# A five-layer graph network: attention scores as product columns, index columns copied ahead of a wait, and an output closed in four pieces

## What was changed

The weights of the attention layers move into a tile WG of 104 columns: 96 of the layer and 8 that VectorE fills once, near the start, with the weights times the two attention vectors, summed by head. One product so gives the rows and both scores; VectorE only copies them. Between layers the division is done by group, ahead of each group's transpose, which now reads ACC, and the bias and the relu are applied by ScalarE as it copies the transposed group. The index columns for the first gathers of each attention layer and of L1 are copied before VectorE waits for the stored table. After the last layer, division, bias, relu and the addition into X run over pieces of 16, 16, 16 and 1 blocks, and each piece has its own store. `nc.scalar.activation(..., Relu, bias=...)` takes one bias per partition, from BCOL.

```diff
@@ -132,10 +132,11 @@
         iota_col = sb("iota_col", [P, 1])
         ident = sb("ident", [P, P])
         ones = sb("ones", [P, P])
-        WTS = sb("WTS", [D, 14, D])
+        WTS = sb("WTS", [D, 11, D])
+        WG = sb("WG", [D, LAYERS, WT + HEADS])
         WE = sb("WE", [P, P // DE, D])
         ROWS = sb("ROWS", [P, 7 + 4 * LAYERS, D])
-        BCOL = sb("BCOL", [D, 3])
+        BCOL = sb("BCOL", [D, 3 + LAYERS - 1])
         DD = sb("DD", [P, NBP, HEADS])
         DDP = sb("DDP", [P, NBP, PARTS, HEADS], bf16)
         dinv = sb("dinv", [P, NBP])
...
         for l in range(LAYERS):
-            PLAN += [(f"gat{l}", "scores"), (f"attend{l}", "attend")]
+            PLAN += [(f"gat{l}", "dense"), (f"attend{l}", "attend")]
 
 
 
         STORED = [16] + [16 + 16 * NG * (n + 1) for n in range(LAYERS)]
 
         AHEAD = 3
+        PIECES = [(0, 16), (16, 16), (32, FULL - 32), (FULL, 1)]
+        assert FULL + 1 == NB
         FLIP_AT, PRODUCT_AT = 11, 16
         LATE_FLIP_AT, LATE_PRODUCT_AT = 18, 22
 
...
-            sp.dma_start(WTS[:, W_GAT:W_GAT + LAYERS, :], L3_W.rearrange("l a b -> a l b")).then_inc(weights_in, 16)
+            sp.dma_start(WG[:, :, 0:D], L3_W.rearrange("l a b -> a l b")).then_inc(weights_in, 16)
...
             sp.wait_ge(rel_rows_stored, 16)
-            sp.wait_ge(result_ready, 1)
-            sp.dma_start(out[0:FULL * P, :].rearrange("(b p) d -> p b d", p=P), X[:, 0:FULL, :]).then_inc(out_done, 16)
+            for n, (at, count) in enumerate(PIECES[:-1]):
+                sp.wait_ge(result_ready, n + 1)
+                sp.dma_start(out[at * P:(at + count) * P, :].rearrange("(b p) d -> p b d", p=P),
+                             X[:, at:at + count, :]).then_inc(out_done, 16)
+            sp.wait_ge(result_ready, len(PIECES))
             sp.dma_start(out[FULL * P:N, :], X[0:REST, FULL, :]).then_inc(out_done, 16)
-            sp.wait_ge(out_done, 32)
+            sp.wait_ge(out_done, 16 * len(PIECES))
...
-            def lift(t):
+            def lift(t, bias=None):
+
+                how = {} if bias is None else {"bias": BCOL[:, bias:bias + 1]}
 
                 def copy(g, half):
                     act.wait_ge(SEM["flipped"], g + (t.base["flipped"] + 1))
 
                     act.wait_ge(SEM["made"], g + (t.base["made"] - 1))
-                    nc.scalar.activation(zT[0:D, half, :], psA[0:D, :], ACT.Copy).then_inc(SEM["lifted"], 1)
+                    nc.scalar.activation(zT[0:D, half, :], psA[0:D, :], ACT.Copy if bias is None else ACT.Relu, **how)\
+                      .then_inc(SEM["lifted"], 1)
                 in_pairs(copy)
...
             for l in range(LAYERS):
-                lift(Stage(f"gat{l}"))
+                lift(Stage(f"gat{l}"), bias=2 + l if l else None)
...
-            def dense_stage(t, z, w):
+            def dense_stage(t, z, weights, width=D):
 
                 def product(g, half):
                     pe.wait_ge(SEM["lifted"], g + (t.base["lifted"] + 1))
 
                     pe.wait_ge(SEM["taken"], g + (t.base["taken"] - 1))
                     for q in range(Q):
-                        last = nc.tensor.matmul((psD, psC)[half][:, q * D:(q + 1) * D],
-                                                zT[0:D, half, q * P:(q + 1) * P], WTS[:, w, :], start=True, stop=True)
+                        last = nc.tensor.matmul((psD, psC)[half][:, q * width:(q + 1) * width],
+                                                zT[0:D, half, q * P:(q + 1) * P], weights, start=True, stop=True)
                     last.then_inc(SEM["made"], 1)
...
-                dense_stage(Stage(f"gat{l}"), H, W_GAT + l)
+                dense_stage(Stage(f"gat{l}"), ACC if l else H, WG[:, l, :], WT + HEADS)
...
             dve.wait_ge(x_in, 32)
-            dve.wait_ge(const_in, 14 * 16)
+            dve.wait_ge(const_in, 15 * 16)
+            dve.wait_ge(weights_in, (8 + P // DE) * 16)
+            for l in range(LAYERS):
+                for n, r in enumerate((R_ASRC, R_ADST)):
+                    link(v.tensor_tensor(SB[0:D, 0:D], WG[:, l, 0:D], ROWS[0:D, r + l, :], ALU.mult))
+                    link(v.tensor_reduce(WG[:, l, D + n * HEADS:D + (n + 1) * HEADS],
+                                         SB[0:D, 0:D].rearrange("p (h c) -> p h c", h=HEADS), AX.X, ALU.add))
             normalise()
...
-            def take(t, use, banks=(psD, psC), prepare=None):
+            def take(t, use, banks=(psD, psC), prepare=None, width=D):
 
 
                 def use_group(g, half):
                     dve.wait_ge(SEM["made"], g + (t.base["made"] + 1))
-                    use(g, banks[half][:, 0:Q * D].rearrange("p (b d) -> p b d", b=Q)).then_inc(SEM["taken"], 1)
+                    use(g, banks[half][:, 0:Q * width].rearrange("p (b d) -> p b d", b=Q)).then_inc(SEM["taken"], 1)
...
+            t1 = Stage("L1")
+
+            def sources(six, half):
+
+                v.tensor_copy(NOW[:, half, 0:SIX * U], cols_now[:, ds(SIX * U * six, SIX * U)]).then_inc(SEM["idx_ready"], 1)
+
             link(v.tensor_tensor(ACCF, H[:, :, :], over_blocks(row(R_BE)), ALU.add))
             v.memset(plan[:, 7:8], 0.0).then_inc(table_ready, 1)
+            dve.wait_ge(cols_in, 16)
+            sources(0, 0)
+            sources(1, 1)
             dve.wait_ge(table_stored, STORED[0])
             link(v.tensor_copy(ACCF, H[:, :, :]))
             v.tensor_scalar(REL_neg[1], REL[:, 0:TILES], -1.0, None, ALU.mult).then_inc(rel_ready, 1)
...
-            dve.wait_ge(cols_in, 16)
-            sources(0, 0)
-            sources(1, 1)
             add_product(0, 0, 0, 0)
...
                 def attend_to(g, p):
 
-                    part = ds(Q * g, Q)
-                    by_head = [H[:, part, :], HOT_flat[:, 0:Q * D].rearrange("p (b d) -> p b d", b=Q)]
-
-                    dve.wait_ge(SEM["taken"], g + score.base["taken"])
-                    v.tensor_copy(ACC[:, part, 0:D], p)
-                    for n, r in enumerate((R_ASRC, R_ADST)):
-                        last = v.tensor_tensor(by_head[n], p, row(r + l).broadcast_to([P, Q, D]), ALU.mult)
-                    last.then_inc(SEM["scored"], 1)
-                    dve.wait_ge(SEM["scored"], g + (score.base["scored"] + 1))
-                    for n, to in enumerate((ACC[:, part, D:WT], DD[:, part, :])):
-                        last = v.tensor_reduce(to, by_head[n].rearrange("p b (h c) -> p b h c", h=HEADS), AX.X, ALU.add)
-                    return last
-                take(score, attend_to)
-
+                    part = slice(Q * g, Q * g + Q)
+                    v.tensor_copy(ACC[:, part, :], p[:, :, 0:WT])
+                    return v.tensor_copy(DD[:, part, :], p[:, :, WT:WT + HEADS])
+
+                def divide(g):
+
+                    part = ACC[:, Q * g:Q * g + Q, 0:D].rearrange("p b (h c) -> p b h c", h=HEADS)
+                    by = ACC[:, Q * g:Q * g + Q, D:WT].unsqueeze(3).broadcast_to([P, Q, HEADS, C])
+                    return v.tensor_tensor(part, part, by, ALU.mult)
+
+                take(score, attend_to, prepare=divide if l else None, width=WT + HEADS)
+
+                t = Stage(f"attend{l}")
+
+                def sources(it, half):
+
+                    v.tensor_copy(NOW[:, half, 0:BT], IDX[:, ds(2 * BT * it + BT * half, BT)])\
+                     .then_inc(SEM["idx_ready"], 1)
+                for half in range(2):
+                    sources(0, half)
                 for s in range(PARTS):
                     link(v.tensor_copy(DDP[:, :, s, :], DD[:, :, :]))
                     if s < PARTS - 1:
@@ -1874,12 +1895,6 @@
 
                 v.tensor_scalar(REL_neg[1], REL[:, 0:TILES], -1.0, None, ALU.mult).then_inc(rel_ready, 1)
 
-                def sources(it, half):
-
-                    v.tensor_copy(NOW[:, half, 0:BT], IDX[:, ds(2 * BT * it + BT * half, BT)])\
-                     .then_inc(SEM["idx_ready"], 1)
-                for half in range(2):
-                    sources(0, half)
                 link(v.memset(ACC[:, :, :], 0.0))
 
                 link(v.memset(lone[:, :], -BIG))
...
                 dve.wait_ge(SEM["acc_step"], t.end["acc_step"])
                 link(v.tensor_scalar(ACC[:, :, D:WT], ACC[:, :, D:WT], 1e-16, None, ALU.add))
                 link(v.reciprocal(ACC[:, :, D:WT], ACC[:, :, D:WT]))
+            for at, n in PIECES:
+                piece = slice(at, at + n)
                 for h in range(HEADS):
-                    part = ACC[:, :, h * C:(h + 1) * C]
-                    link(v.tensor_tensor(part, part, ACC[:, :, D + h:D + h + 1].broadcast_to([P, NBP, C]), ALU.mult))
-                link(v.tensor_tensor(ACCF, ACCF, over_blocks(row(R_GATB + l)), ALU.add))
-                if l < LAYERS - 1:
-                    link(v.tensor_scalar(H[:, :, :], ACCF, 0.0, None, ALU.max))
-            v.scalar_tensor_tensor(X[:, :, :], ACCF, 0.0, X[:, :, :], ALU.max, ALU.add).then_inc(result_ready, 1)
+                    part = ACC[:, piece, h * C:(h + 1) * C]
```

(22 more changed lines are left out.)

## The computation

```python
# L1:  msg = relu(x[src] + edge_attr @ We + be);  aggr = segment_sum(msg, dst)
# L3, three times:
h = (x @ W[l]).reshape(N, H, C)
alpha_s = einsum('nhc,hc->nh', h, a_src[l])
alpha_d = einsum('nhc,hc->nh', h, a_dst[l])
e = leaky_relu(alpha_s[src] + alpha_d[dst], 0.2)
ex = exp(e - segment_max(e, dst)[dst])
alpha = ex / (segment_sum(ex, dst)[dst] + 1e-16)
out = segment_sum(h[src] * alpha, dst).reshape(N, H * C) + b[l]
x = relu(out)
# at the end:  out = x_before_L3 + x
```

## The kernel as it stood

| what | value |
|---|---|
| time, median of 3 runs | 12354.43 us (12354.32 to 12355.26) |
| profiled execution, its own time and span | 12329.05 us, span 12327.0 us |
| busy: PE, PEld, DVE, ACT, POOL | 49%, 43%, 41%, 33%, 64% |
| gathers from the attention table and from L1's table | 4980 and 1612 |
| last accumulation of the first attention layer ends, division begins | 7931.9, 7933.7 us |
| first transpose of the second `gat` stage; last of its score sums ends | 7948.1, 7986.9 us |
| VectorE's distance between groups there | 2.63 us |
| granted TensorE clock in 7948 to 7956, 7956 to 7965, 7965 to 7976, 7976 to 7987 us | 0.50, 0.88, 0.50, 0.81 |
| four transposes; four products of 96 columns, at clock 0.50 | 1.06; 1.99 us |
| the same at the high clock | 0.60; 1.10 us |
| scores' tensor operations on a group, each | 0.55 us |
| last store: X ready, end of the span | 12316.0, 12327.0 us |

### One profiled run, no edit

One profiled execution on the slowest core, in us unless ns is written; L12 is line 12 of the kernel. 1 busy time (PEld: TensorE's weight loads), 2 busy tenths in 40 slices (PEclk: granted clock), 3 DMA queues, 4 the chain that ended last, 5 costly groups with the idle time before them and its releaser, 6 DMA issues.

```text
span 12327.0 us, 135596 instructions
## 1 busy us (share of the span) xinstructions
PE 6088.9 (49%) x36060; PEld 5310.7 (43%) x36060; DVE 5089.2 (41%) x15885; ACT 4118.9 (33%) x10791; POOL 7913.0 (64%) x8254
## 2 busy tenths in 40 slices
PE   0389721445555567997444434434344443444443
PEld 0288611334444446876333333433333343333333
DVE  8555300032222224223444444544444454444445
ACT  0299300034444441101333333333333323333332
POOL 2877777567777750001777777577777757777775
PEclk8555765766666667998555555555555555555555
DMA  9144521222222224886222222222222222222222
GB/s 284 37 103 103 143 59 39 55 53 53 53 53 53 53 49 134 249 255 182 67 67 67 69 67 67 59 64 69 67 68 68 67 54 69 69 67 67 69 67 59
DMA packets 1052978, 1046.24 MB, mean 85 GB/s; under 512 B 641674, under 2 KB 758198, under 8 KB 1051984
## 3 DMA queue, kind: packets, MB, share of 16 engines
q1 hardware_dynamic: 704688, 614.67, 17.2%
q0 software_dynamic: 263776, 336.86, 13.4%
q10 hardware_dynamic: 83808, 86.39, 2.1%
HBM read 938.74 MB, written 100.17 MB: 84 GB/s over the span
## 4 chain that ended last, share of the span: by engine, by line
POOL 61%; issue 21%; PE 11%; DVE 5%; DMA 1%; ACT 1%; DVEq 0%; POOLq 0%; SPq 0%; ACTq 0%; PEldq 0%
POOL sb_HG L586 48%; POOL edge_counts L639 13%; PE sums L1038 4%; PE sums L951 1%; PE psA L1038 1%; PE psB L1038 1%; PE psD L1038 1%; PE psC L1038 1%; DVE sb_HG L1322 1%; DVE sb_ACC L2050 1%; DVE sb_HG L1323 0%; PE psD L935 0%; DMA edge_counts<-sb_HG 0%; PE psB L927 0%; DMA sb_HG<-attention_table,sb_NOW 0%
## 5 line engine op out<-in xcount | busy, mean ns | idle before, releaser
L586 POOL DMA_INDIRECT sb_HG<-attention_table,sb_NOW x4980 | 4727.4, 949 | 2993.5 <-issue 1513.3
L951 PE MATMUL sums<-sb_HG 128*128 128x100 f32 x9984 | 2064.3, 398 | 443.7 <-ACT sb_HG L711 426.9
L951 PEld LDWEIGHTS sums<-sb_HG 128*128 128x128 f32 x9984 | 2031.4, 312 | 453.7 <-ACT sb_HG L711 435.9
L639 POOL DMA_INDIRECT edge_counts<-sb_HG x1625 | 1634.0, 1006 | 697.7 <-issue 490.0
L707 ACT ACTIVATE sb_H<-sb_iota_row,sb_H 128x128 f32<-128x128 f32 x6656 | 2029.2, 388 | 138.1 <-PE sums L951 65.6
L586 POOL DMA_INDIRECT sb_HG<-feature_table,sb_NOW x1612 | 1523.0, 945 | 643.2 <-issue 491.0
L2050 DVE TENSOR_TENSOR sb_ACC<-sb_ACC,sums 128x100 f32 x4992 | 1274.7, 255 | 1155.9 <-PE sums L951 618.9
L961 PEld LDWEIGHTS sums<-sb_HG 128*128 128x128 f32 x6656 | 1313.4, 297 | 328.7 <-issue 328.5
L961 PE MATMUL sums<-sb_HG 128*128 x6656 | 1329.3, 382 | 157.3 <-ACT sb_HG L711 74.5
L800 ACT ACTIVATE psC<-sb_SB 128x128 f32<-128x128 f32 x156 | 43.8, 281 | 3925.8 <-DVE sb_SB L2003 3925.8
L1570 DVE TENSOR_TENSOR sb_ACC<-sb_ACC,sums 128x97 f32 (+1 forms) x3328 | 848.2, 255 | 606.9 <-PE sums L961 127.7
(11 more groups left out here) (507 smaller groups left out, 8917.9 us busy)
## 6 DMA issues: line engine op xcount, KB each, us to landing
sb_HG<-edge_counts SPq DMA_DIRECT2D x1152, 256.0 KB, 3.3
sb_H<-rel_rows SPq DMA_DIRECT2D x312, 512.0 KB, 3.9
sb_HG<-attention_table,sb_NOW POOLq DMA_INDIRECT x4980
sb_HG<-in_edge_attr_dram SPq DMA_DIRECT2D x201, 384.0 KB
edge_counts<-sb_LW ACTq DMA_DIRECT2D x12, 6272.0 KB, 43.1
edge_counts<-sb_HG POOLq DMA_INDIRECT x1625
sb_HG<-feature_table,sb_NOW POOLq DMA_INDIRECT x1612, 2.5
sb_EA<-in_edge_attr_dram SPq DMA_DIRECT2D x201, 128.0 KB, 2.5
```

What stands on the lines that cost most here:

```text
L586: pool.indirect_dma_start(to, None, rows, bass.IndirectOffsetOnAxis(ap=index, axis=0)).then_inc(landed, 16)
L639: pool.indirect_dma_start(every_count, bass.IndirectOffsetOnAxis(ap=slot_of[:, f:f + 1], axis=0), tally[:, f:f + 1], None).then_inc(scatte ...
L951: last = nc.tensor.matmul(bank[:, k // 4, k % 4 * width:(k % 4 + 1) * width], HOT[:, hot, k, :], G[:, slot, k, 0:width], start=True, stop= ...
```

## A guess before measuring

The prediction took GpSimd's gathers to bound the attention layers and L1, so only stretches between them count. Savings of 27.6 + 22.8 + 4.2 + 4.3 + 6.5 = 65 us gave 12290 us, between 12272 and 12309 us.

## Measured

Change in run time: -0.69%.

| | before | after |
|---|---|---|
| time, median of 4 runs | 12354.85 us (12354.32 to 12358.67) | 12270.22 us (12267.53 to 12272.61) |
| profiled execution, span | 12327.0 us | 12270.4 us |

The ratio is 0.9931, with a 95% interval of 0.9914 to 0.9948: the kernel is 84.6 us faster.

What follows compares the result with a forecast made beforehand.

Steps and rivals of the forecast that it cites:

- GpSimd's gathers bound the kernel: Attention layers and L1's gathers: one indirect DMA about every 1.25 us, nearly never waiting; only the stretches between stages count.
- The closing taken off the path: Between attention layers: bias, relu and most of the division leave VectorE before the first transpose; about 13.8 us saved, twice.
- The pace of the thirteen groups: Product groups of each attention layer: from 2.63 us, VectorE-bound, to 2.2 us; 7.6 us saved, three times.
- the other case: Whole change with the clock high throughout: 85 us saved instead of 65 us.
- the mixture: Product groups: clock alternating as before, so 2.2 us a group, between 2.5 us at clock 0.5 and 1.7 us at full.
- the full-clock pace: Product groups with TensorE as the limit: some 1.7 us a group at full clock.
- 104 columns cost like 96: Products of the attention layers: 104 columns should cost TensorE like 96.
- Index copies ahead of the wait: Index copies no longer follow the store's landing: 1.4 us saved, three times, and 4.3 us at L1.
- Output in pieces: End of the kernel: only the third and fourth stores remain behind VectorE, instead of nearly 11 us of one; 6.5 us saved.
- Columns made early: Weight columns prepared early: a few us of VectorE, in a stretch that waits for the scatters.
- A slower cadence of the gathers: All 6592 gathers going from 1.25 to 1.265 us would cost 99 us, time 12388 us; slower kernel given 0.02.

## Looking back

### Why the prediction was right in its path and too small in its sum

The main cause of the 84.6 us is that VectorE no longer stands in the stretches between the gather stages. Those stretches shrank by 59.0 us between the later attention layers and by 17.2 us in the first, of 84.4 us that the traces add up to. The larger part is the scores. Eight score columns in the product, put alone on the kernel before, brought 15.0 us between two layers (102 to 87 us), 15.7 us in the first layer and a ratio of 0.9963; with the scores given back to VectorE in the changed kernel it lost 16.3 us in a later layer and 15.8 in the first. The other part is the closing of a layer, division by group with bias and relu on ScalarE. It was not run alone: it is the difference between the kernel before with the columns alone (a gap of 87.0 us) and the changed kernel with its index columns copied late again (74.8 us), 12.2 us.

Point by point:

- GpSimd's gathers bound the kernel, and only the stretches between them count: right. In all six traces the gap between layers moved the next stage as a whole, and a stage of 1660 gathers kept its 2077 to 2089 us.
- The closing taken off the path was put at 13.8 us: 12.2 us by that difference. The bias and relu make ScalarE's copy of a transposed group 0.68 us instead of 0.59, and a group at full clock takes 1.48 us instead of 1.39, about 1 us in a stage. The two differences of 0.09 us match, but no run has the bias and relu apart from the division.
- The pace of the thirteen groups was put at 2.2 us, worth 7.6 us a layer. This is the step that failed. The columns measured 15.0 to 16.3 us a layer, twice as much: by the kernel with the columns alone 45.7 us over the three layers, against 22.8 in the sum. The errors of all other terms together took back 4 us. The sum read the alternating clock of the old stage (0.50, 0.88, 0.50, 0.81) as something given, and carried it over. But there VectorE needed 2.63 us for each group and TensorE, at full clock, 1.10 us for the products and 0.60 for the transposes, so at full clock it stood idle a third of the time, and the clock fell again. With VectorE out of the way TensorE was busy for 14.0 of 14 us, the clock rose 7 to 11 us after the first transpose and did not fall again within the stage. The groups took 2.52 us only while it was low, then 1.39 us (1.48 in the later layers). The prediction did give the other case, 85 us with the clock high throughout, which is nearly what came, but forecast the mixture. That the 85 comes so close is in part luck: it has every group at 1.7 us, where the first took 2.52 us and the later ones 1.39 to 1.48. In the Trainium skill the page "TensorE: Matmul & The Clock Gate", in its section "What's actually happening", states that the default clock is throttled and activity releases it; the traces agree in that the clock stood at 1.00 with the columns and went back to 0.50 when the scores were given to VectorE again. They do not show which feature of TensorE's load decides. In the kernel before, TensorE was busy for 11.00 of 11 us at 0.50 ahead of the second rise, and with the scores given back to VectorE in the changed kernel it was busy for 15.06 of 16 us and the clock stayed at 0.50. So that VectorE's pace kept the clock from staying high is shown by putting the columns in and taking them out; that it did so by TensorE's idle time is the likely reason, not shown. The stretches of the kernel before, in the view of windows used above:

```profile
7956.00:7965.00 9.00, 6.22 (x45) 5.55 (x44) 8.55 (x18) 2.37 (x4) 0.00 (x0) 0.88 0.33 89
7965.00:7976.00 11.00, 11.00 (x52) 10.16 (x52) 10.45 (x22) 2.37 (x4) 0.00 (x0) 0.50 0.29 78
```

- Most of this part's gain is the clock. At the low clock a group would have come down from 2.63 to 2.52 us only (an estimate from the groups at that level), 12 steps of 0.11 us or 1.3 us a stage; the measured steps of the second layer add up to 18.4 us instead of 31.6.
- Even the full-clock pace was put too slow, at 1.7 us a group, the sum of both TensorE operations. Their records overlap: the products start 0.45 us after the transposes of the next group. What follows one another in the rows of the later layers is transposes 0.61 us, ScalarE's copy 0.68 us, and the next transposes, each with a wait of 0.04 to 0.15 us, 1.48 us in all; without the bias the copy is 0.59 us and the sum 1.39. So the rows put the pace at full clock on this chain and not on TensorE's work alone; no run shows it apart.
- 104 columns cost like 96: right. Eight records take 1.04 us at full clock (1.10 before), 1.87 us at the low one (1.86 in the second group before).
- Index copies ahead of the wait: put at 1.4 us for an attention layer and 4.3 us at L1. Putting them back cost 2.2 us in each later layer, 1.7 in the first and 1.9 us at L1. That the four together, 8.0 us, come near the 8.5 forecast is luck: one term was too small and the other too large. At L1 the gather did start 4 us earlier relative to the landing, but under VectorE's copy of 4992 columns, and took 3.12 us.
- Output in pieces: 6.5 us forecast, 6.3 us measured from the last gather to the end (72.1 to 65.8), and the 72.1 us came back when it was undone. 5.8 of them lie behind the last accumulation. VectorE was to take as long in four pieces as at once; it took 0.6 us longer, 17.4 us instead of 16.8.
- Columns made early: a few us of VectorE in a stretch that waits for the scatters. L1's table was ready 1.0 us later in one execution and not later in others, so nothing can be seen of it.
- A slower cadence of the gathers was named as the strongest danger. It did drift, by 21 us of busy time over 4980 gathers between the two profiles. Since four variants with different parts of the change all have a median of 944 ns, the change isn't its cause; what sets it from one execution to another stays open.

With the measured sizes the sum is twice 15.0 + 12.2 + 2.2 us, then 17.2 for the first attention layer, 1.9 for L1 and 6.3 for the end, 84.2 us together. This is no test of its own: the three parts of a later layer are differences of four gaps in a row (102.0, 87.0, 74.8, 72.6 us), so they add up in any case. The test is that the columns gave nearly the same put in alone and taken out of the whole, 15.0 and 16.3 us.

### What to carry to other kernels

When one engine paces a loop in which TensorE takes part, don't carry TensorE's old clock over to the loop without that engine. Here the clock no longer fell back once VectorE was out of the way, and that was worth more than the shorter work itself: a group went from 2.63 to 1.39 us, where 2.52 would have been the pace at the low clock. Where one queue of gathers bounds the kernel, add up the stretches from the last gather of a stage to the first of the next; they repeat within 1 us where whole times scatter by 20. Before a transfer from GpSimd's queue is moved ahead, look at what VectorE runs in its new place.

### What the runs showed of the hardware that was not expected

An indirect DMA issued by GpSimd while VectorE copied 4992 fp32 columns from SBUF to SBUF took 3.12 us instead of 0.97. It ended at 2521.05 us, 0.12 us after VectorE's following conversion of 1664 columns ended at 2520.93. It took 3.12 us also in the changed kernel with the scores back on VectorE, and in that with one closing at the end, and 0.97 us in each kernel in which the index copies came behind these two instructions. The Trainium skill's page "SBUF — State Buffer", section "🔬 SBUF: two separate sides", describes this as an exclusive lock of a port pair shared by VectorE and GpSimd, held while VectorE runs such a copy, so that GpSimd can't write descriptors. The trace agrees in that the gather ended only once VectorE was through with both instructions, 0.12 us later in each of the three kernels; that it was the port is not shown, as no run here moved that copy away while it left the gather early. The first gather of a later attention layer, beside the 1.03 us conversion alone, took 1.11 us.
